# A graph attention layer on eight cores: the casts and rests of the first projection reordered, and the guard of the maxima as a reduction

**Profile.** How to read it: one execution, slowest core, us unless ns; L and a number is a source line. 1 busy time by engine, 2 the same in 40 slices (tenths; PEclk the granted TensorE clock), 3 DMA queues, 4 the chain that set the end, 5 groups by cost and what they waited for, 6 DMA issues and landing times.

```text
span 158.3 us, 2755 instructions; the slowest of 8 cores (156.6 to 158.3 us)
## 1 busy us (share of the span) xinstructions
PE 150.7 (95%) x1041; PEld 106.2 (67%) x1041; DVE 135.6 (86%) x230; ACT 107.7 (68%) x128; POOL 71.4 (45%) x50
## 2 busy tenths in 40 slices
PE   7899999999999999999999999999999999999960
PEld 7559765555555555589999998899855555564430
DVE  1399998789989998889969999999999999972872
ACT  3042556959999999999949689989599593121042
POOL 1052599653335977787550553399000005700121
PEclk9999999999999999999999999999999999999998
DMA  4999999999999953424440859430030000000014
GB/s 85 275 296 301 329 325 343 295 322 337 309 335 319 312 167 110 125 94 130 135 137 0 203 134 333 148 109 28 0 115 22 0 0 0 0 4 0 0 66 149
DMA packets 8075, 25.30 MB, mean 160 GB/s; under 512 B 896, under 2 KB 1024, under 8 KB 7936
## 3 DMA queue, kind: packets, MB, share of 16 engines
q1 hardware_dynamic: 8016, 25.11, 50.3%
q10 hardware_dynamic: 48, 0.03, 0.1%
HBM read 24.29 MB, written 0.85 MB: 159 GB/s over the span
## 4 chain that ended last, share of the span: by engine, by line
PE 80%; DVE 10%; issue 4%; DMA 3%; POOLq 0%; POOL 0%
PE ps L997 11%; PE ps L998 11%; PE ps L1001 11%; PE ps L1034 9%; PE ps L1036 9%; PE ps L1035 9%; PE ps L971 7%; PE ps L1113 5%; PE ps L943 4%; DMA S<-fq 3%; PE ps L939 3%; DVE S L747 2%; DVE S L741 2%; DVE ps L714 1%; DVE ps L692 1%
## 5 line engine op out<-in xcount | busy, mean ns | idle before, releaser
L1034 PE MATMUL ps<-S,V 128*128 128x208 f16 (+1 forms) x152 | 43.3, 285 | 0.4 <-DVE S L747 0.4
L1036 PE MATMUL ps<-S,V 128*128 128x208 f16 (+1 forms) x152 | 43.2, 284 | 0.0
L1035 PE MATMUL ps<-S,V 128*128 128x208 f16 (+1 forms) x152 | 43.2, 284 | 0.0
L997 PE MATMUL ps<-qs,xs 128*128 128x416 f16 (+1 forms) x136 | 40.6, 298 | 0.0
L1001 PE MATMUL ps<-qs,xs 128*128 128x416 f16 (+1 forms) x136 | 40.6, 298 | 0.0
L998 PE MATMUL ps<-qs,xs 128*128 128x416 f16 (+1 forms) x136 | 40.6, 298 | 0.0
L379 POOL TENSOR_TENSOR xs<-V,xs 128x1024 f16<-128x1024 f32 x13 | 27.7, 2135 | 16.4 <-ACT xs L420 16.4
L384 POOL TENSOR_TENSOR V<-v,V 128x1024 f16<-128x1024 f32 x8 | 17.3, 2166 | 16.8 <-ACT V L438 16.8
L1034 PEld LDWEIGHTS ps<-S,V 128*128 128x128 f16 x152 | 14.9, 98 | 5.8 <-DVE S L747 1.5
L417 ACT ACTIVATE V<-V,sc 128x1024 f32<-128x1024 f32 x13 | 14.8, 1142 | 5.7 <-DVE sc L581 5.7
L1036 PEld LDWEIGHTS ps<-S,V 128*128 128x128 f16 x152 | 14.9, 98 | 4.4
(11 more groups left out here) (102 smaller groups left out, 248.9 us busy)
## 6 DMA issues: line engine op xcount, KB each, us to landing
v<-x_nat SPq DMA_DIRECT2D x13, 512.0 KB, 5.2
adj_t<-adjT SPq DMA_DIRECT2D x13, 416.0 KB, 8.2
V<-xT SPq DMA_DIRECT2D x7, 512.0 KB, 14.1
V<-xT SPq DMA_DIRECT2D x3, 1024.0 KB, 20.6
S<-fq SPq DMA_DIRECT2D x4, 465.0 KB, 6.9
S<-WgT SPq DMA_DIRECT2D x4, 256.0 KB, 10.3
W_n<-W SPq DMA_DIRECT2D x1, 1024.0 KB, 21.9
xs<-x_rows SPq DMA_DIRECT2D x3, 256.0 KB, 3.9
```

What stands on the lines that cost most here:

```text
L997: nc.tensor.matmul(dst[:, j, :], x_hi, q_high, start=(k == 0), stop=False)
L1034: nc.tensor.matmul(dst, x_hi, w_hi, start=(t == 0 and lo == 0), stop=False)
L1035: nc.tensor.matmul(dst, x_hi, w_lo, start=False, stop=False)
L1036: last = nc.tensor.matmul(dst, x_lo, w_hi, start=False, stop=(t == T - 1))
```

**Starting point.**

| what | value |
|---|---|
| median of 3 runs | 160.68 us (160.33 to 161.73) |
| the profiled execution's own time | 160.61 us |
| its span, slowest core (all cores 156.6 to 158.3) | 158.3 us |
| granted TensorE clock, cores | 0.992 to 0.999 |
| busy: TensorE, VectorE, ScalarE, GpSimd | 150.7, 135.6, 107.7, 71.4 us |
| VectorE busy in the 30 us from 90 to 120 | 29.30 us |
| TensorE busy from 32 to 90 us | all of it |
| first scores matmul, third scores matmul start | 29.23, 29.83 us |
| one-wide join (L589) and guard (L590) at 25.5 us | 0.29, 0.15 us |

**Task.**

```python
f = x @ Wf + bf                      # x: 3327 x 512, all weights 512 x 512
g = x @ Wg + bg
e = relu(f @ g.T)
scores = where(adj > 0, e, NEG)      # adj: 3327 x 3327
attention = softmax(scores, axis=1)
out = layernorm(x + attention @ (x @ W + bW))
```

**Patch.** ScalarE casts xq and Wf in two instructions with a semaphore each, where it was one cast of both. VectorE takes xq's rest before the two maxima of the chunk. TensorE does the products with xq's rest ahead of those with Wf's rest (interleaved the other way round in the last chunk). The guard of the joined maxima is a `tensor_reduce` over pairs (maximum, constant) where it was a `tensor_scalar`. `neg_bg` is made by ScalarE and no longer by VectorE.

```diff
         sc = sb("sc", [P, 32], F32)
+        floored = sb("floored", [P, 4, 2], F32)
...
             for k in range(1, KC):
-                pool.wait_ge(fq_hi, k)
+                pool.wait_ge(Wf_hi, k)
                 nc.gpsimd.tensor_tensor(Wf_r[:, 1, k - 1, :], Wf_s[:, k, :], fq_hi32[:, k - 1, NQ:NQ + D],
                                         ALU.subtract).then_inc(Wf_lo, 1)
...
             for k in range(1, KC):
                 act.wait_ge(f_in[k], 16)
-                nc.scalar.copy(fq_r[:, 0, k - 1, :], fq_s[:, k, 0:NQ + D]).then_inc(fq_hi, 1)
+                nc.scalar.copy(xq_r[:, 0, k - 1, :], xq_s[:, k, :]).then_inc(xq_hi, 1)
+                nc.scalar.copy(Wf_r[:, 0, k - 1, :], Wf_s[:, k, :]).then_inc(Wf_hi, 1)
+            act.wait_ge(f_in[0], 16)
+            nc.scalar.activation(neg_bg[:, :], bg_c, ACT.Copy, scale=-1.0).then_inc(nbg_ready, 1)
             for m in range(KC):
-                act.wait_ge(f_in[m], 16)
                 act.wait_ge(f_done, m + 1)
...
-                link(nc.vector.tensor_reduce(sc[:, dst:dst + w], laid, AX.X, ALU.max))
-                nc.vector.tensor_scalar(sc[:, dst:dst + w], sc[:, dst:dst + w], LEAST_MAX, None,
-                                        ALU.max).then_inc(peak_joined, 1)
+                link(nc.vector.tensor_reduce(floored[:, 0:w, 0], laid, AX.X, ALU.max))
+                nc.vector.tensor_reduce(sc[:, dst:dst + w], floored[:, 0:w, :], AX.X, ALU.max).then_inc(peak_joined, 1)
...
+            link(nc.vector.memset(floored[:, :, 1], LEAST_MAX))
...
             for k in range(KC):
                 dve.wait_ge(f_in[k], 16)
+                if k:
+                    dve.wait_ge(xq_hi, k)
+                    nc.vector.tensor_tensor(xq_r[:, 1, k - 1, :], xq_s[:, k, :], fq_hi32[:, k - 1, 0:NQ],
+                                            ALU.subtract).then_inc(xq_lo, 1)
                 amax(stat(XQ_STAT + k), xq_s[:, k, :])
                 amax(stat(WF_STAT + k), Wf_s[:, k, :])
-                if k:
-                    dve.wait_ge(fq_hi, k)
-                    nc.vector.tensor_tensor(xq_r[:, 1, k - 1, :], xq_s[:, k, :], fq_hi32[:, k - 1, 0:NQ],
-                                            ALU.subtract).then_inc(xq_lo, 1)
-            nc.vector.tensor_scalar(neg_bg[:, :], bg_c, -1.0, None, ALU.mult).then_inc(nbg_ready, 1)
...
             for k in range(1, KC):
-                pe.wait_ge(fq_hi, k)
+                pe.wait_ge(xq_hi, k)
+                pe.wait_ge(Wf_hi, k)
                 for m in range(KC):
                     f_product(m, k, 0, 0)
+                pe.wait_ge(xq_lo, k)
+                if k < KC - 1:
+                    for m in range(KC):
+                        f_product(m, k, 0, 1)
                 pe.wait_ge(Wf_lo, k)
-                pe.wait_ge(xq_lo, k)
                 for m in range(KC):
-                    f_product(m, k, 1, 0)
-                    last = f_product(m, k, 0, 1, stop=(k == KC - 1))
-                    if k == KC - 1:
-                        last.then_inc(f_done, 1)
+                    if k < KC - 1:
+                        f_product(m, k, 1, 0)
+                    else:
+                        f_product(m, k, 0, 1)
+                        f_product(m, k, 1, 0, stop=True).then_inc(f_done, 1)
```

More of the change, by code:

```diff
@@ L182, in gnn_kernel @@
         fbg_parts = sem("fbg_parts")
-        fq_hi, xq_lo, Wf_lo = sem("fq_hi"), sem("xq_lo"), sem("Wf_lo")
+        xq_hi, Wf_hi, xq_lo, Wf_lo = sem("xq_hi"), sem("Wf_hi"), sem("xq_lo"), sem("Wf_lo")
         nbg_ready, fbg_ready, f_done, f_ready = sem("nbg_ready"), sem("fbg_ready"), sem("f_done"), sem("f_ready")
```

**After the run.** The edit saved 0.6% of the run time.

The changed kernel takes 159.44 us (median of 16 runs) where the kernel before, run beside it, took 160.34. The ratio is 0.994, with a 95% interval of 0.992 to 0.996: 0.6 to 1.3 us faster. One execution of each kernel was in a slower state (186 us) and is left out of the ratio. The profiled execution took 159.26 us; its spans are 156.1 to 157.0 us where they were 156.6 to 158.3.

The account below looks back on a forecast made before the run. The prediction took TensorE, 95% busy in the first 29 us, as the limit. It summed 0.83 us (f products' hole) and 0.35 us (gaps at the first scores) to some 1.2 us, giving 159.5 us, range 158.7 to 160.5.

Parts of the forecast that it names:

- the hole in the f products: TensorE's pause after the first four f products, until 10.98 us; closing it would end f at 16.43 instead of 17.26, 0.83 us gained.
- a second cast: Casting xq and Wf separately on ScalarE would cost about 0.1 us more before the first f product.
- the rest of xq standing ahead of the two maxima: On VectorE, with xq cast apart, this would finish xq's rest near 9.5 us, so TensorE would not wait for it.
- the three moves that the forecast tied together: In the f stage: xq's rest before the maxima, xq cast apart, and its products moved first; together 0.83 us gained.
- TensorE alone set the pace before: In the first 29 us TensorE, 95% busy with almost no gap, is the limit; only starting its work earlier counts.
- the shorter guard: At 0.2 us instead of 1.69, it ends the scale chain 1.5 us earlier; the first q cast starts near 27.0, not 28.49.
- the gaps at the first scores: TensorE's gaps of about 0.1 and 0.25 us before 29.23 and 29.83 would close, adding 0.35 us.
- the loads of x are in before they are used: Behind the earlier TensorE work, x would already be loaded when needed; no cost was counted for it.
- nothing is given back: After the first scores the engines follow TensorE, so the gain of some 1.2 us reaches the end.
- The rival: VectorE, 29.30 us busy from 90 to 120, sets the later pace, moved rests collide with GpSimd's: about 160.8 us; no separate chance.

**Why the prediction was right, and where it was not.**

**Main cause.** Two waits between VectorE and GpSimd are gone from the first 25 us, and each alone is worth about 0.6 us of the 0.9. The first held VectorE's rest of xq (xq minus its rounded part) and with it TensorE's f products. The second held the guard (the `tensor_scalar` that floors the four joined maxima). With only the guard changed into a reduction, the kernel took 159.78 us beside 160.35 (0.05 to 1.2 us faster). With everything but the guard it took 159.52 beside 160.35 (0.2 to 1.1 us faster). Both together give 159.44 against 160.34. They do not add up, because two chains run side by side and the later one starts the scores: TensorE's own products, and the scale chain (maximum of the third piece of x, joined maxima and guard on VectorE; ScalarE's second split of x and first cast of q; q's rest).

**The time.** 159.5 us was forecast and 159.44 measured. That it came so close is in part luck: 1.2 us was taken off 160.68, but the kernel before took 160.34 beside the changed one and the gain is 0.9, with 1.2 near the upper end of its interval (0.6 to 1.3). In the two profiled executions the third scores matmul of the slowest core came 1.46 us earlier, and the one of the core that the forecast was read from 1.32; 0.51 us of the latter is only that the first rounded chunk arrived at 7.74 and not 8.25 us.

**Right: the hole in the f products.** 0.83 us was forecast: 0.93 for the hole, less 0.1 for a second cast. The stretch from the first rounded product to the last is 7.06 us on the core of the forecast, from 7.99, so the 0.93 came as forecast there; at the median of the cores it is 7.20 from 7.88, 0.68 us. The second cast cost more: the first rounded product starts 1.21 us after its chunk's first cast does and not 1.02 (core 7). From that cast to the end of f the same core took 8.27 us for 9.01, a gain of 0.74. Where the second rounded chunk arrives late another hole stays: the one core that still had 7.79 us waited 0.51 us there.

**Wrong: what closed it.** The forecast gave the credit to the rest of xq standing ahead of the two maxima. With the maxima put back in front the kernel took 159.31 us and no loss is seen. The step that counts is which of the two engines begins its subtraction first. The one that comes second waits: VectorE's 128x416 rest took 0.58 us when it started 0.04 us ahead of GpSimd's, and 1.52 us when it started 0.02 us behind. With one cast for both operands GpSimd always came first and the kernel took 160.16 us. The split cast makes VectorE first. It pays only if TensorE doesn't then wait for GpSimd's rest, which becomes the long one (1.49 for 1.09 us): with the split cast alone the kernel took 160.29 us, the time of before. Either the new order of the products or the rest ahead of the maxima cures that, and undoing one of the two cost nothing measurable (159.22 and 159.31 us).

So of the three moves that the forecast tied together the split cast is the one without which the hole stays; the place of the rest and TensorE's order stand in for each other.

This agrees with the Trainium skill, page "SBUF — State Buffer", section "SBUF: two separate sides", which says that an instruction of VectorE with two inputs in SBUF and one of GpSimd take a shared pair of ports as an exclusive lock, and that the one that starts first holds it for its whole length.

**Wrong: that TensorE alone set the pace before.** The forecast read TensorE's 95% busy as the limit, and counted the shorter guard as what keeps the first q cast from holding back the gain. On seven of eight cores before, the third scores matmul was set by the scale chain, 0.54 to 0.57 us after TensorE could have started it. The rows of core 7 before show it as a gap between the second and the third:

```profile
29.23 0.34 PE L997 MATMUL ps<-qs,xs 128*128 128x416 f16 x1
29.41 0.34 PE L998 MATMUL ps<-qs,xs 128*128 128x416 f16 x1
29.83 0.35 PE L1001 MATMUL ps<-qs,xs 128*128 128x416 f16 x1
```

The busy share hides it, since each row counts 0.34 us and starts stand 0.18 apart. The guard's wait was therefore worth 0.55 us at once. That it is nearly the same on seven cores has a reason, and it let the earlier end of f through: the guard ended with GpSimd's add, and the add needs f. An earlier end of f moved both chains.

**Partly right: the gaps at the first scores.** 0.35 us was added because the gaps would close. They closed by 0.06 us on core 7 (from the end of the q products to the third scores matmul, 0.74 us before and 0.68 after); over the cores the third scores matmul stood 0.55 us behind TensorE's chain at the median before and 0.3 after. The step that failed is "the loads of x are in before they are used". VectorE waited for the transfer of the third piece of x on all eight cores, in the kernel before as in the one after. Before, that cost nothing, since the guard had to wait for the add anyway; after, the chain starts from it. Core 7, before and after:

```profile
19.69 1.22 DVE L570 TENSOR_REDUCE stats<-V 128x1 f32<-128x1024 f32 x1 [0.40 <-DMA V<-xT]
26.36 1.15 ACT L417 ACTIVATE V<-V,sc 128x1024 f32<-128x1024 f32 x1 [2.23 <-DVE sc L581]
...
19.88 1.22 DVE L573 TENSOR_REDUCE stats<-V 128x1 f32<-128x1024 f32 x1 [0.28 <-DMA V<-xT]
25.03 1.15 ACT L418 ACTIVATE V<-V,sc 128x1024 f32<-128x1024 f32 x1 [0.71 <-DVE sc L584]
```

From the maximum of that piece to ScalarE's second split of x it took 5.34 to 6.67 us before, with the guard held in between, and 5.14 or 5.15 us on every core after. The chain is no longer held by GpSimd, it starts with the arrival of the data, and it still sets the start of the scores on six of eight cores (28.51 against 28.02 us on core 7).

**Right: the guard.** 0.2 us was forecast for the four-wide reduction beside GpSimd's add and it took 0.16, from 1.69; the chain from the first joined maximum to the second split of x shrank from 5.34 to 3.82 us, the 1.5 forecast. Core 7, from which this was read, was the worst of the eight: the old guard took 0.35 to 1.69 us on them, and always ended with the GpSimd instruction that it met, 0.02 to 0.03 us behind it (24.31 and 24.29 us on core 7). The one-wide `tensor_scalar` of the same chain was never held (0.15 us beside GpSimd's subtraction of 2.13 us). The Trainium skill, page "Vector Engine (DVE) Microarchitecture Reference", section "5.1 Performance modes — why throughput varies by op and dtype", lists `tensor_scalar` and not reductions among what reads one SBUF tensor through both ports. By that rule a reduction is free of the lock, and the trace agrees with 0.16 us in the middle of a 1.94 us add.

**Right: nothing is given back.** The rival had VectorE, 29.30 us busy from 90 to 120, take the gain away again. It did not: the rest of the span behind the third scores matmul is 128.52 us at the median before and 128.47 after.

**What to carry to other kernels.**

Where VectorE and GpSimd both subtract the same chunk, look at the start times to the hundredth: the order in which they are released decides which of the two takes the long way, and the engine that waits for them should ask first for the result of the one that goes first. A tiny VectorE instruction on a serial chain should be a kind that doesn't wait for GpSimd; here the four-element `tensor_scalar` waited, and the four-element reduction did not. And before a busy TensorE is called the limit, look at the starts of its matmuls for a spacing wider than the steady one, and write down each chain that ends there; removing one wait gains only up to the next chain, here the arrival of a piece of x that the forecast had not counted.

**What the runs showed of the hardware that was not expected.**

- A four-element `tensor_scalar` of VectorE took up to 1.72 us beside a GpSimd `tensor_tensor` of 1.95 us, where one-element ones took 0.15 to 0.22 beside GpSimd's `tensor_tensor` instructions; a four-element reduction took 0.16 beside the same add.
- When both subtracted, the wait stood inside the duration and not as idle time: VectorE's rest, 0.05 us behind GpSimd's of 1.09 us, counted 1.49 us and ended 0.45 us after it on all eight cores before (10.84 and 10.39 us on core 7).
- A lead of 0.04 us of VectorE, or of 0.02 us of GpSimd, was enough to decide the order on every core profiled.
- GpSimd's second subtraction (chunk 2) took 1.27 to 1.31 us on nearly every core where it was not held, the first and third 1.09 to 1.11, in every kernel. No experiment asked why.
